# Routing choice by reductions, and expert weights and biases loaded in another order

**Trace summary.** How to read it: one execution, slowest core, us unless ns; L and a number is a source line. 1 busy time by engine, 2 the same in 40 slices (tenths; PEclk the granted TensorE clock), 3 DMA queues, 4 the chain that set the end, 5 groups by cost and what they waited for, 6 DMA issues and landing times. The chain is left out here.

```text
span 1251.9 us, 19252 instructions
## 1 busy us (share of the span) xinstructions
PE 1102.1 (88%) x6433; PEld 952.7 (76%) x6436; DVE 720.1 (58%) x1970; ACT 341.6 (27%) x794; POOL 608.7 (49%) x625
## 2 busy tenths in 40 slices
PE   1675789799999999997799999999994599999967
PEld 1453568588888888886588888888883599999954
DVE  8978668903444444342427777777777355454536
ACT  1538332401111121111101111111211133343337
POOL 3777777777777777770001111111112355555525
PEclk9999978799999999998899999999996799999988
DMA  7999700033433433213045544535447422222236
GB/s 282 335 392 389 309 2 1 8 106 106 157 107 117 147 107 111 101 54 105 0 176 178 202 155 150 202 126 193 146 146 247 145 73 73 69 73 73 72 106 234
DMA packets 76335, 180.75 MB, mean 144 GB/s; under 512 B 28930, under 2 KB 58252, under 8 KB 66508
## 3 DMA queue, kind: packets, MB, share of 16 engines
q1 hardware_dynamic: 44984, 151.67, 33.6%
q0 software_dynamic: 19776, 15.76, 4.6%
q10 hardware_dynamic: 11476, 12.07, 3.0%
HBM read 122.12 MB, written 57.33 MB: 143 GB/s over the span
## 5 line engine op out<-in xcount | busy, mean ns | idle before, releaser
L458 POOL DMA_INDIRECT weights_by_cell<-w_cell,cell x391 | 413.0, 1056 | 140.5 <-issue 136.1
L1148 PE MATMUL ps<-x_rows,w 128*128 128x256 f32 x1300 | 296.4, 383 | 7.4 <-DMA w<-weights_by_cell 7.1
L1148 PE MATMUL ps<-w 128*128 128x256 f32 x1300 | 301.1, 385 | 1.1 <-ACT w L850 1.1
L1148 PEld LDWEIGHTS ps<-x_rows,w 128*128 128x128 f32 x1300 | 248.0, 192 | 41.2 <-DMA w<-weights_by_cell 7.9
L1148 PEld LDWEIGHTS ps<-w 128*128 128x128 f32 x1300 | 243.4, 192 | 32.7 <-ACT w L850 2.6
L508 POOL DMA_INDIRECT token_and_home_of_slot<-pair,slot_id x50 | 49.6, 992 | 346.7 <-DVE slot_id L779 339.1
L606 DVE TENSOR_TENSOR layer<-ps,w 128x1024 bf16<-128x1024 f32 x87 | 105.0, 1216 | 26.2 <-PE ps L987 26.1
L1466 DVE TENSOR_SCALAR hidt<-ps,b1t 128x128 f32<-128x128 f32 x232 | 65.3, 344 | 90.6 <-PE ps L1322 90.6
L1334 PE MATMUL ps<-w,hidt 128*128 (+1 forms) x464 | 109.8, 380 | 0.0
L1322 PEld LDWEIGHTS ps<-xt,w1s 128*128 128x128 f32 x880 | 106.9, 192 | 2.8
L1322 PE MATMUL ps<-xt,w1s 128*128 128x128 f32 x880 | 107.1, 275 | 0.0
(11 more groups left out here) (237 smaller groups left out, 1371.3 us busy)
## 6 DMA issues: line engine op xcount, KB each, us to landing
w<-weights_by_cell SPq DMA_DIRECT2D x49, 1600.0 KB, 6.9
weights_by_cell<-w SPq DMA_DIRECT2D x26, 1600.0 KB, 8.4
w<-in_L_ffn_w_dram SPq DMA_DIRECT2D x32, 512.0 KB, 8.8
weights_by_cell<-w_cell,cell POOLq DMA_INDIRECT x391
w<-in_x_dram ACTq DMA_DIRECT2D x1, 3072.0 KB
hot<-in_x_dram ACTq DMA_DIRECT2D x24, 128.0 KB, 2.1
normalised_rows<-hot ACTq DMA_DIRECT2D x24, 128.0 KB, 4.7
out_dram<-w SPq DMA_DIRECT2D x24, 128.0 KB
```

The lines of the kernel that those rows point to most:

```text
L458: pool.indirect_dma_start(adj[:, :], bass.IndirectOffsetOnAxis(ap=cell[0:m, c:c + 1].bitcast(U32), axis=0), w_cell[0:m, n, half * CH + j:h ...
L1148: mm = pe.matmul(bank(k % 2, 0, D), ring[:, place_of(k), s * P:(s + 1) * P], tab[q][:, s, :], start=(s == 0), stop=(s == NT - 1))
```

**Old kernel.**

| | before |
|---|---|
| median of 3 runs | 1244.68 us (1244.25 to 1253.59) |
| profiled execution | 1253.59 us, span 1251.9 us |
| TensorE matmul busy | 1102.1 us (88%) |
| VectorE busy | 720.1 us (58%) |
| ScalarE busy | 341.6 us (27%) |
| GpSimd busy | 608.7 us (49%) |
| HBM read, written | 122.12 MB, 57.33 MB |

**Computes.**

```python
for W, b, g, be in ((W1, b1, ln_g1, ln_b1), (W2, b2, ln_g2, ln_b2)):
    h_res = h
    h = _gcn_conv(h, row, col, ew, dis, W, b)
    h = relu(_layernorm(h, g, be)) + h_res
...
gate_logits = x @ gate_w + gate_b
topk_vals, topk_idx = jax.lax.top_k(gate_logits, K)      # K = 2 of 16
topk_w = jax.nn.softmax(topk_vals, axis=-1)
h = jax.nn.relu(jnp.einsum('bsh,ehf->bsef', x, w1) + b1)
expert_out = jnp.einsum('bsef,efh->bseh', h, w2) + b2
sel = jnp.take_along_axis(expert_out, topk_idx[:, :, :, None], axis=2)
moe = jnp.sum(topk_w[..., None] * sel, axis=2)
```

**Change tried.**

`choose` no longer uses the instructions that return the eight largest values and their indices. For each of the two it reduces to the maximum, marks and numbers the equal entries, reduces to the lowest number, and makes the one-hot row; between the two it overwrites the first winner. The seat of the last but two tile, which stood inside the last `finish_tile`, comes after it, and the last choice comes before the seat of the last but one. The sum that goes into x1_rows is made before the statistics and not after x2. The SyncE queue issues the upper weights of experts 6 and 8 to 15 only once the last tile is finished. The expert stage loads all rows of b2 at its start, where it had loaded four experts' first and the others after two blocks.

```diff
@@ -251,11 +251,12 @@
         pair = sb("pair", [P, 2, NT, 2], I32)
         slot_id = sb("slot_id", [P, 2, NT], I32)
         eids = sb("eids", [P, EXPERTS])
+        eids_up = sb("eids_up", [P, EXPERTS])
         base = sb("base", [P, EXPERTS])
         live = sb("live", [P, 1])
+        neg = sb("neg", [P, EXPERTS])
         logit = sb("logit", [P, EXPERTS])
-        tops = sb("tops", [P, 8])
-        top_at = sb("top_at", [P, 8], U32)
+        cand = sb("cand", [P, EXPERTS + 1])
         which = sb("which", [P, 2])
         one = sb("one", [P, 2, 2, EXPERTS])
         both = sb("both", [P, 2, EXPERTS], BF16)
@@ -386,14 +387,16 @@
                 for e in range(3):
                     load_up(sp, e)
                 sp.wait_ge(ov_ps, 2 * VT)
-                sp.wait_ge(agg_read, 2 * NT - 1)
-                for e in range(6, EXPERTS):
+                sp.wait_ge(fold_ready, 2 * VT)
+                load_up(sp, 7)
+                sp.wait_ge(z_ready, 2 * NT)
+                for e in (5, 6):
                     load_up(sp, e)
-                sp.wait_ge(fold_ready, 2 * VT)
-                sp.wait_ge(z_ready, 2 * NT)
-                load_up(sp, 5)
-                for e in (5, 6, 12):
                     load_down(sp, e)
+                for e in range(8, EXPERTS):
+                    load_up(sp, e)
+                    if e == 12:
+                        load_down(sp, e)
                 sp.wait_ge(small_in, 16 * 11)
 
 
@@ -491,11 +494,15 @@
                     pool.iota(pair[:, k, :, 1], pattern=[[P, NT]], base=k * REGION, channel_multiplier=1).then_inc(routing, 1)
                 pool.iota(eids[:, :], pattern=[[1, EXPERTS]], base=0, channel_multiplier=0,
                           allow_small_or_imprecise_dtypes=True).then_inc(routing, 1)
+                pool.iota(eids_up[:, :], pattern=[[1, EXPERTS]], base=EXPERTS, channel_multiplier=0,
+                          allow_small_or_imprecise_dtypes=True).then_inc(routing, 1)
                 pool.iota(base[:, :], pattern=[[REGION, EXPERTS]], base=0, channel_multiplier=0,
                           allow_small_or_imprecise_dtypes=True).then_inc(routing, 1)
+                pool.memset(neg[:, :], -3.4e38).then_inc(routing, 1)
+                pool.memset(cand[:, EXPERTS:EXPERTS + 1], EXPERTS - 1.0).then_inc(routing, 1)
                 pool.memset(before[:, 0, :], 0.0).then_inc(routing, 1)
                 pool.memset(live[:, :], 1.0).then_inc(routing, 1)
-                pool.wait_ge(routing, 8)
+                pool.wait_ge(routing, 11)
 
                 pool.affine_select(out=live[:, :], in_=live[:, :], compare_op=ALU.is_gt, fill=0.0, base=LAST,
                                    pattern=[[0, 1]], channel_multiplier=-1).then_inc(routing, 1)
@@ -705,7 +712,7 @@
                         dve.wait_ge(combined, k - 1)
                     dve.tensor_tensor(fold[:, k % 2, 0:w], reach[:, 0:w], reach[:, 1:w + 1], ALU.subtract).then_inc(fold_ready, 1)
 
-                def finish_tile(q, d, i, nxt, r_seat=None):
+                def finish_tile(q, d, i, nxt):
 
                     bias, gain, shift = (vec[:, 3 * q + k, :] for k in range(3))
                     dve.tensor_tensor(u, bank(2 + i % 3, 0, D), tab[q][:, d, :], ALU.add).then_inc(agg_read, 1)
@@ -713,8 +720,6 @@
                     dve.scalar_tensor_tensor(y, u, dis[:, d:d + 1], bias, ALU.mult, ALU.add).then_inc(y_made, 1)
                     if nxt is not None:
                         folding(nxt)
-                    if r_seat is not None:
-                        seat(r_seat)
                     dve.wait_ge(y_made, i + 1)
                     dve.wait_ge(y_marked, i + 1)
                     link(dve.copy_predicated(y, mark[:, 0, 0:D].bitcast(I32), zeros[:, 0:D]))
@@ -736,6 +741,7 @@
                         dve.wait_ge(xt_in[r % 2], 16 * (r // 2 + 1))
                         dve.tensor_tensor(x1s, z, xt[:, r % 2, :], ALU.add).then_inc(xt_used, 1)
                         dve.wait_ge(xt_used, r + 1)
+                        dve.tensor_tensor(x1_rows[:, d, :], x1s, beta[:, :], ALU.add)
                         link(dve.bn_stats(stats[:, 1, :], x1s))
                         dve.bn_aggr(small[:, 1, 0:2], stats[:, 1, :]).then_inc(var_x, 1)
                         dve.wait_ge(std_x, r + 1)
@@ -744,7 +750,6 @@
                             dve.wait_ge(x2_out[r % XRING], 16 * (r // XRING))
                             dve.wait_ge(x2_turned, r - XRING + 1)
                         dve.tensor_scalar(x2[:, r % XRING, :], x1s, small[:, 1, 0:1], small[:, 1, 2:3], ALU.subtract, ALU.mult).then_inc(x2_ready, 1)
-                        dve.tensor_tensor(x1_rows[:, d, :], x1s, beta[:, :], ALU.add)
                         dve.wait_ge(x2_ready, r + 1)
 
                 def choose(r):
@@ -753,12 +758,14 @@
                     dve.wait_ge(logit_ps, r + 1)
                     dve.tensor_tensor(logit[:, :], bank(6, 0, EXPERTS), gbias[:, :], ALU.add).then_inc(logit_read, 1)
                     dve.wait_ge(logit_read, r + 1)
-                    link(dve.max(tops[:, :], logit[:, :]))
-                    did(dve.tensor_copy(best[:, :, d], tops[:, 0:2]))
-                    link(dve.max_index(top_at[:, :], tops[:, :], logit[:, :]))
-                    link(dve.tensor_scalar(which[:, :], top_at[:, 0:2], EXPERTS - 1.0, None, ALU.min))
-                    link(dve.tensor_tensor(one[:, r % 2, :, :], eids[:, :].rearrange("p (a e) -> p a e", a=1).to_broadcast([P, 2, EXPERTS]),
-                                           which[:, :].rearrange("p (a e) -> p a e", e=1).to_broadcast([P, 2, EXPERTS]), ALU.is_equal))
+                    for k in range(2):
+                        link(dve.tensor_reduce(best[:, k, d:d + 1], logit[:, :], AX_X, ALU.max))
+                        link(dve.tensor_scalar(cand[:, 0:EXPERTS], logit[:, :], best[:, k, d:d + 1], -float(EXPERTS), ALU.is_equal, ALU.mult))
+                        link(dve.tensor_tensor(cand[:, 0:EXPERTS], cand[:, 0:EXPERTS], eids_up[:, :], ALU.add))
+                        link(dve.tensor_reduce(which[:, k:k + 1], cand[:, :], AX_X, ALU.min))
+                        link(dve.tensor_scalar(one[:, r % 2, k, :], eids[:, :], which[:, k:k + 1], None, ALU.is_equal))
+                        if k == 0:
+                            link(dve.copy_predicated(logit[:, :], one[:, r % 2, 0, :].bitcast(I32), neg[:, :]))
                     if d == NT - 1:
                         link(dve.tensor_scalar(one[:, r % 2, :, :], one[:, r % 2, :, :], live[:, 0:1], None, ALU.mult))
                     dve.tensor_tensor(both[:, r % 2, :], one[:, r % 2, 0, :], one[:, r % 2, 1, :], ALU.add).then_inc(chosen, 1)
@@ -789,18 +796,18 @@
                         folding(nxt)
                     for d in done_at(q, t):
                         dve.wait_ge(combined, k + 1)
+                        finish_tile(q, d, i, nxt)
+                        nxt = None
                         r = i - NT
-                        finish_tile(q, d, i, nxt, r - 2 if r == NT - 1 else None)
-                        nxt = None
                         if r == 1:
-                            dve.wait_ge(routing, 9)
-                        if 2 <= r < NT - 1:
+                            dve.wait_ge(routing, 12)
+                        if r >= 2:
                             seat(r - 2)
                         if r >= 1:
                             choose(r - 1)
                         i += 1
+                choose(NT - 1)
                 seat(NT - 2)
-                choose(NT - 1)
                 seat(NT - 1)
                 dve.wait_ge(slot_ready, NT)
                 dve.wait_ge(total_ps, 1)
@@ -1210,8 +1217,8 @@
             gam = sbi("gam", [P, D])
             gb_in, diag_ready = sem("gb_in"), sem("diag_ready")
 
-            b_in, b2_in, b2_rest, counts, tv, table_ready, gap_ready, exp_ready = (
-                sem(n) for n in ("b_in", "b2_in", "b2_rest", "counts", "table_chain", "table_ready", "gap_ready", "exp_ready"))
+            b_in, b2_in, counts, tv, table_ready, gap_ready, exp_ready = (
+                sem(n) for n in ("b_in", "b2_in", "counts", "table_chain", "table_ready", "gap_ready", "exp_ready"))
             ids_in = [sem(f"ids_in{k}") for k in range(IDS)]
             b1_ps, b1_ready = sem("b1_ps"), sem("b1_ready")
             xb_in = [sem(f"xb_in{k}") for k in range(ring)]
@@ -1367,16 +1374,14 @@
                         for b in range(usual, BLOCKS):
                             block_of_rows(b, b == BLOCKS - 1)
 
-                def load_b2(act, lo, hi, landed):
-                    at = place_of_expert(lo) * D
-                    act.dma_start(b2b[:, at:at + (hi - lo) * D],
-                                  g["eb2"][lo:hi].rearrange("(a e) d -> a (e d)", a=1).to_broadcast([P, (hi - lo) * D])).then_inc(landed, 16)
-
                 @block.scalar
                 def _(act):
```

(12 more changed lines are left out.)

**After the run.** The kernel now needs 1.2% more time.

| | before | after |
|---|---|---|
| median | 1248.22 us (1244.25 to 1253.59, 4 runs) | 1262.97 us (1258.82 to 1263.91, 4 runs) |
| ratio | | 1.012, 95% interval 1.0098 to 1.0143 |
| profiled execution's span | 1251.9 us | 1264.1 us |

The account below looks back on a forecast made before the run. VectorE was taken to set the second layer's period in place of TensorE. Loop 13 us, tail 3 and handover 2 sum to 18 us, on 1244.7 us giving 1263 us, range 1252 to 1272.

Parts of the forecast that it names:

- VectorE close behind TensorE: Second layer: TensorE always busy, VectorE waits only 0.54 us per tile for it; the count matmul needs the choice.
- The choice's length: Routing choice on VectorE: 14 dependent steps instead of 8, 0.20 us apart, so 2.9 us, 1.05 more per tile.
- 0.6 us too much per tile, 13 us over the loop: Second layer: 1.15 us added less 0.54 us wait; VectorE sets the period, last of some 23 tiles 13 us later.
- The tail: Last tile to counts: two choices (2 x 1.1 us) and one seat (0.85 us) uncovered, 3 us more.
- The handover: Before the experts: 13 loads wait for the last tile, bias rows compete, late counts cover much; 2 us more.
- The strongest way to the other side: If VectorE's new steps cost under 0.20 us and slack absorbs them, only 3 us tail remains: 1248 us; within 1%: 0.19.

**Why the prediction was right in time and direction, and wrong in the sizes of its terms.**

The forecast was 1263 us (1252 to 1272), slower by over 1% with a chance of 0.78; it took 1262.97 us. The terms were 13 us in the loop (the second layer's, from its first finished tile to its last), 3 in the tail (from there to the counts of rows per expert) and 2 in the handover (from the counts to the experts' first transposes), 18 us in all. The trace has 6.0, 3.3 and 5.5, and the measured loss is 15.0 us. That the time was hit to 0.1 us is luck: the loop was 7 us too dear, the handover 3.5 us too cheap, and the other 3.5 us are the starting point, as the kernel before, forecast from 1244.7 us, has a median of 1248.2 over its four runs.

**Main cause of the measured loss: two halves of nearly the same size.** With VectorE's changes alone (choice by reductions, seats and beta sum moved) the kernel took 1.0059 times as long as before, 7.4 us more; with 13 expert loads waiting for the last tile where four had waited, all bias rows sent at once, and VectorE as it was, 1.0061 times, 7.6 us more. The whole change cost 15.0 us. In the first half a ring (choice, TensorE's count and transposes, ScalarE, VectorE's mark) sets the period of the second layer's loop in place of TensorE, and the tail behind it is longer: 9.4 us by the trace, of which the handover gives 3.8 back. The longer choice alone is 5.7 of the 9.4 us and cost no time (0.9999 times as long). So the loss takes the other two edits too: by the traces the beta sum's new place adds 2.8 us to the loop, and the moved seats 0.85 us to the tail and 1.6 us between the counts and the last scatter; no run times them apart. The second half arises because the row ids that open the expert stage then stand behind transfers that start only with VectorE's last tile: they waited 12.33 us for their gather, and 5.20 before.

**Where the change acts: VectorE close behind TensorE, right.** The forecast read a 0.54 us wait for TensorE per tile as the reserve, a longer choice as the thing that uses it up, and TensorE's count matmul as the place where it holds TensorE. After the change VectorE had no such wait in any later tile, and the weight load of the count waited 0.39 us for the choice.

**The choice's length: mis-sized, 3.16 us and not 2.9.** The 0.20 us spacing came from instructions with tensor operands. Those with a scalar per partition came at 0.27 us, and there are four. The choice cost 1.31 us more per tile, not 1.05. Small instructions are dear here: with 16 elements per partition one took 0.17 us, with 256 it took 0.43. The Trainium skill, page "VectorE: DVE Perf Modes", section "The TRN2 errata — SBUF-src ops pay a fixed extra latency per instruction", says that VectorE's operations that read SBUF run slower than the specification by a fixed cost per instruction, and not by a constant factor. The rows agree as far as they go: sixteen times the elements took 2.5 times as long.

**The step that failed: 0.6 us too much per tile, 13 us over the loop.** The excess was taken as the added work (1.15 us) less one wait (0.54 us). VectorE's other waits were counted as fixed. One was not: the wait for ScalarE's mark was 1.14 us only because ScalarE first took TensorE's transposes, and as VectorE slid back against TensorE it fell to 0.37 us. So the sum is 1.31 + 0.12 - 0.54 - 0.77 = 0.12 us, near the measured 13.06 - 12.89 = 0.17; the rest is the gap of 0.04 us that follows an instruction even without a wait. Over 19 tiles 0.17 us is 3.2 us; 0.3 us comes from the second tile, 1.2 us from an early tile of 14.05 us, and 1.3 us from the last two, which were shorter before (12.46 and 12.38 us) and now are not: 6.0 us in all. Nor did VectorE's work itself set the period, as the forecast had it. With the mark made ahead of the transposes, and every VectorE change kept, the loop went back to 307.59 us from 313.64, and VectorE waited 0.33 us per tile for TensorE again; that shows what the wait hung on.

**The tail: right.** Two choices and one seat outside the cover were put at 3 us and measured 3.31. With the longer choice alone the tail grew by 2.4 us (forecast 2.2); the rest is the seat (forecast 0.85).

**The handover: mis-sized, 2 us forecast.** The forecast read eleven loads as issued when TensorE ended its last strip, and so 13 as moved by 9.4 us. The eleventh was issued at 956.66, after the last tile, like the three behind it, so nine moved, by some 8.7 us. The forecast saw that the loads move back with the last tile and that the bias rows compete, but took most of it as covered by the late counts. It wasn't: loads that wait for VectorE's last tile are late together with the counts. The trace shows 5.5 us against before (4.45 of it in the wait for the ids, 1.6 in the later scatter, which the forecast left out), and against the kernel with only VectorE's changes it is 23.16 - 13.88 = 9.3 us. What the forecast missed is that late counts are covered when the loads do not wait for them: with the choice alone the counts came 5.7 us later, the handover shrank from 17.7 to 12.7 us, and the kernel took 0.9999 times as long. By the traces, holding the loads back gives this cover away: the handover no longer shrinks when the counts come late. The times don't show that step, as the two halves just add (7.4 + 7.6 = 15.0).

**The strongest way to the other side** was 1248 us, with loop excess taken up by slack and only the tail left. About the loop it was as far off as the forecast, 6 us too little against 7 too much, and it left out the handover. Its condition did not hold either: the new steps cost 0.23 us each on average, more than 0.20.

**What stays open.** One trace each can't place the parts of the handover: the loads alone cost 5.0 us in time and show 2.05 in their trace, the bias rows 2.6 and 0.11. The early tile of 14.05 us was seen in all three kernels that had the new choice and ScalarE's old order, and not taken apart; with the mark made first, that tile took 13.08 us and the next 12.70, together twice 12.89. No run times the beta sum's place and the seats' place by themselves.

**What to carry to other kernels.**

Before adding work to the engine that is second in line, list each of its waits and ask what the awaited engine was itself doing: a wait behind another engine's in-order list may shrink when yours slips, and it is then reserve, or a ring that sets the period. A transfer that is issued on a wait belongs to the chain of that wait: issue it on the earliest event that frees its memory, as lateness elsewhere can then be covered by it. When a small transfer opens the next stage, what was sent shortly ahead of it can stand on the path, also from another engine's queue; follow the whole chain, here scatter, ids and gather, and not only its last link.

**What was not expected of the hardware.**

An elementwise VectorE instruction over 128 x 16 with a scalar per partition took 0.23 us and the next came 0.27 us after its start; with two tensor operands it was 0.17 and 0.21. Of the 13 loads of 512 KB behind the last tile, the first eight held SyncE's queue for 0.4 to 0.5 us each, and the last four for 2.2 to 2.5 us each; the DMA share was 0.52 in the window from 960 to 964 us and 1.0 to 1.1 from 964 to 976. The first transfers of the next block, which need none of those loads, followed 0.55 us behind the last of them (975.70 and 976.25), with VectorE as before too (966.33 and 966.88).
